# A third logit bank, padding written after the counts, and a new order in two stages of an attention and mixture-of-experts kernel

## The diff under test

Four things change. The query-major logits get a bank for each of their three units (`ASK`), bank 7 among them, and TensorE waits for the maxima of the same unit one head earlier; what was in bank 7 moves to `TURN` and `BACK`, the q projection from r 11 to 12 and the v projection from r 12 to 14, and `x3_sum` stands ahead of the maxima in step r 12. `xg` is no longer filled with padding in full: each expert gets one padding tile behind its last row (`pad_ends`), once the counts are known, and the spare tiles are filled at the start. In the first stage TensorE makes keys and values ahead of turning the second norm, VectorE does `router_1` behind the first norm, and GpSimd's scatter is split around the two rstds. In the last stage both sums of a batch stand ahead of `last_shift` of the one before.

```diff
...
         idle = sb("idle", [P, NT])
+        ends_i = sb("ends_i", [P, E], U32)
         late, more = sb("late", [P, C]), sb("more", [P, C])
...
         bank = [ctx.enter_context(nc.psum_tensor(f"bank{k}", [P, L], F32)) for k in range(8)]
-        BACK, TURN, PV, MISC = bank[4:]
+        BACK, TURN, PV = bank[4:7]
+        ASK = [bank[0], bank[1], bank[7]]
...
         sem("kq_consts", 16)
-        for k in range(2):
-            sem(f"filled{k}", 32)
-        sem("ends_filled", 32)
+        for k in range(LAYERS):
+            sem(f"spare_filled{k}", 16)
+        sem("padded", 16 * E)
         sem("out_stored", 16)
...
         sem("counted", 1)
-        sem("table", 13)
+        sem("table", 14)
         sem("listed", 1)
...
-            def scatter(n):
+            def scatter(n, tiles=range(T)):
                 gp.wait_ge(S["slot"], at("slot", n, 4))
...
                 gp.wait_ge(S[k + "_normed"], at(k + "_normed", b, T))
-                gp.wait_ge(S[f"filled{b % 2}"], at(f"filled{b % 2}", n // 2, 32))
-                for t in range(T):
+                for t in tiles:
                     for c in range(2):
...
             for i in A_STEPS:
+                if 0 <= i - 4 < B:
+                    scatter(i - 4, range(1))
                 if 0 <= i - 2 < B:
...
                 if 0 <= i - 4 < B:
-                    scatter(i - 4)
+                    scatter(i - 4, range(1, T - 1))
                 if i + 1 < B:
                     rstd("la", i + 1)
+                if 0 <= i - 4 < B:
+                    scatter(i - 4, range(T - 1, T))
                 if i == 0:
...
-            def fill_rows(layer, m):
-                to = xgs[layer][R0:, :].rearrange("(e r) w -> e r w", e=E)[:, m * TS:(m + 1) * TS, :]
-                return to.rearrange("e (p c) w -> p e c w", c=C), pad_rows[:, SPARE:PADS, :, :]
-            def fill(layer, b):
-                n = layer * B + b
-                wait(sp, f"filled{b % 2}", n // 2, 0)
-                for m in (2 * b, 2 * b + 1):
-                    sp.dma_start(*fill_rows(layer, m)).then_inc(S[f"filled{b % 2}"], 16)
-            def fill_ends(layer):
-                wait(sp, "ends_filled", layer, 0)
-                sp.dma_start(*fill_rows(layer, NTOK // TS)).then_inc(S["ends_filled"], 16)
+            def pad_ends(layer):
+                sp.wait_ge(S["table"], at("table", layer, 1))
+                for e in range(E):
+                    r = sp.value_load(ends_i[0:1, e:e + 1], min_val=0, max_val=ROWS - TS)
+                    sp.dma_start(xgs[layer][bass.ds(r, TS), :].rearrange("(p c) w -> p c w", c=C), pad_rows[:, SPARE + e, :, :]
+                                 ).then_inc(S["padded"], 16)
+            def fill_spare(layer):
                 sp.dma_start(xgs[layer][0:R0, :].rearrange("(k p c) w -> p k c w", k=SPARE, c=C),
-                             pad_rows[:, 0:SPARE, :, :]).then_inc(S["ends_filled"], 16)
+                             pad_rows[:, 0:SPARE, :, :]).then_inc(S[f"spare_filled{layer}"], 16)
...
             def experts(layer):
+                pad_ends(layer)
                 sp.wait_ge(S["table"], at("table", layer, PER["table"]))
...
                     wait(sp, f"scattered{k}", layer * B // 2 + B // 2, 0)
-                    sp.wait_ge(S[f"filled{k}"], at(f"filled{k}", layer * B // 2 + B // 2 - 1, 32))
-                sp.wait_ge(S["ends_filled"], at("ends_filled", layer, 32))
+                sp.wait_ge(S["padded"], at("padded", layer, 16 * E))
+                sp.wait_ge(S[f"spare_filled{layer}"], 16)
                 for k in range(NX):
...
             sp.wait_ge(S["pool_const"], made["planes"])
-            for n in range(B):
-                fill(0, n)
-                if n + 4 < B:
-                    load_x(n + 4)
-            fill_ends(0)
+            for k in range(LAYERS):
+                fill_spare(k)
             for k in range(2):
...
                                  ).then_inc(S["kq_consts"], 16)
+            for n in range(4, B):
+                load_x(n)
             experts(0)
...
             load_y(2)
-            fill(1, 0)
             for s in B_STEPS:
...
                         load_y(b + 3)
-                    if r == 14:
-                        fill(1, b + 1)
-                        if b + 1 == B - 1:
-                            fill_ends(1)
                     if r == 11:
...
                     if r == 9:
-                        misc_copy(hT2[:, :], MISC, "t2_turned", "t2_copied", b + 1, ("v_mm", b, 1))
+                        misc_copy(hT2[:, :], TURN, "t2_turned", "t2_copied", b + 1, ("v_mm", b, 1))
                     if r == 10:
-                        misc_copy(k_hi, MISC, "k_mm", "k_hi", b + 1, ("kq_stored", b, 16 * 6))
-                    if r == 11:
+                        misc_copy(k_hi, TURN, "k_mm", "k_hi", b + 1, ("kq_stored", b, 16 * 6))
+                    if r == 12:
                         misc_copy(q_hi, TURN, "q_mm", "q_hi", b + 1, ("kq_stored", b, 16 * 6))
-                    if r == 12:
-                        v_copy(b + 1, MISC)
+                    if r == 14:
+                        v_copy(b + 1, BACK)
                 n = (s - LAG - 4) // 4
...
                 ve.wait_ge(S["counted"], at("counted", n, 1))
+                step(nc.vector.tensor_tensor(ends_i[:, :], bank[4][:, 0:E], region[:, :], ALU.add))
                 step(nc.vector.tensor_tensor(over[:, :, :], bank[4][:, 0:E, None].to_broadcast([P, E, NSTEP]),
...
                     ve.wait_ge(S["logit_mm"], at("logit_mm", h, u + 1))
-                    src = bank[(3 * h + u) % 2]
+                    src = ASK[u]
                     for qt, c in Q_UNIT[u].items():
...
                     table_consts()
+                if i < B:
+                    residual_terms(i)
+                    wait(ve, "xn_turned", i - 2, 1)
+                    norm("la", nrm[i % 2], x0[i % 2], i)
                 if 0 <= i - 3 < B:
...
                     router_1(i - 3, bank[7])
-                if i < B:
-                    residual_terms(i)
-                    wait(ve, "xn_turned", i - 2, 1)
-                    norm("la", nrm[i % 2], x0[i % 2], i)
                 if 0 <= i - 1 < B:
...
                     max_into_q(n)
+                if r == 12 and 0 <= b - 1 < B:
+                    x3_sum(b - 1)
                 if 0 <= s < NHEADS:
...
                     if r == 11:
-                        low_part(k_lo, MISC, k_hi, "k", b + 1)
+                        low_part(k_lo, TURN, k_hi, "k", b + 1)
                     if r == 12:
...
                 if 0 <= b - 1 < B:
-                    if r == 12:
-                        x3_sum(b - 1)
                     if r == 13:
...
                 last_combine(i, 0)
+                last_combine(i, 1)
                 last_shift(i - 1)
-                last_combine(i, 1)
                 last_stats(i)
...
                 pe.wait_ge(S["table_const"], 5)
-                pe.wait_ge(S["table"], at("table", layer, 7))
+                pe.wait_ge(S["table"], at("table", layer, 8))
                 nc.tensor.matmul(bank[4][:, 0:NT], e_mat[:, :], here[:, :], start=True, stop=True, skip_group_check=True)
...
                     pe.wait_ge(S[f"kq_loaded{n % RK}"], at(f"kq_loaded{n % RK}", n // RK, 16 * 5))
-                before_h, before_u = divmod(3 * h + u - 2, 3)
-                wait(pe, "max_done", before_h, Q_MAX[before_u])
+                wait(pe, "max_done", h - 1, Q_MAX[u])
                 for qt, c0 in Q_UNIT[u].items():
-                    ins = nc.tensor.matmul(bank[(3 * h + u) % 2][:, c0:c0 + (qt + 1) * P],
+                    ins = nc.tensor.matmul(ASK[u][:, c0:c0 + (qt + 1) * P],
                                            q_stack[:, n % RK, qt * P:(qt + 1) * P],
...
                     turn(nrm[i % 2], 0, "xn_turned", i, ("xn_ready", i, 1))
+                if i < B:
+                    kv_q(i)
                 if 0 <= i - 2 < B:
...
                     turn(H[:, i - 2, :, :], 7, "h_turned", i - 2, ("h_copied", i - 2, 1))
-                if i < B:
-                    kv_q(i)
                 if 0 <= i - 3 < B:
...
                         pe.wait_ge(S["l2_normed"], at("l2_normed", b + 1, T))
-                        turn(nrm2, 7, "t2_turned", b + 1, ("t2_copied", b + 1, 1))
+                        turn(nrm2, 5, "t2_turned", b + 1, ("t2_copied", b + 1, 1))
                     if r == 10:
-                        project(wk, b + 1, 7, "k_mm", ("k_lo", b + 1, 1))
-                    if r == 11:
+                        project(wk, b + 1, 5, "k_mm", ("k_lo", b + 1, 1))
+                    if r == 12:
                         project(wq, b + 1, 5, "q_mm", ("q_lo", b + 1, 1))
-                    if r == 12:
-                        project_v(b + 1, 7)
+                    if r == 14:
+                        project_v(b + 1, 4)
                 n = (s - LAG - 6) // 4
...
```

## What the kernel has to compute

```python
# x: (8, 512, 128) f32; 16 heads of 8; 8 experts of width 512, two chosen per token
def attn_a(x, ...):                 # linear attention, inside its own layernorm
    xn = layernorm(x) * ln_g + ln_b
    q, k, v = split(xn @ w_qkv + b_qkv)
    s = softmax(einsum('blhd,blhe->bhde', k, v), axis=-1)
    return einsum('blhd,bhde->blhe', q, s).reshape(B, L, D) @ w_out + b_out + x

def attn_b(x, Wq, Wk, Wv, Wo):      # causal softmax attention
    logits = einsum('bhqd,bhkd->bhqk', x @ Wq.T, x @ Wk.T) * Dh ** -0.5
    attn = softmax(where(causal_mask, -max, logits))
    return (attn @ (x @ Wv.T)) @ Wo.T

def ffn(h, Wr, br, W1, b1, W2, b2, ln_w, ln_b):   # top 2 of 8 experts
    vals, idx = top_k(h @ Wr.T + br, 2)
    w = softmax(vals)
    for e in range(8):
        cw = sum(w * (idx == e), axis=-1)
        out += cw[:, None] * (gelu(h @ W1[e].T + b1[e]) @ W2[e].T + b2[e])
    return layernorm(out + h) * ln_w + ln_b

x = x + attn_a(layernorm(x), ...)
x = x + ffn(layernorm(x), ...)
x = x + attn_b(layernorm(x), ...)
x = x + ffn(layernorm(x), ...)
```

## Baseline

| what | value |
|---|---|
| median of 3 runs | 1022.52 us (1022.2 to 1026.72) |
| profiled execution's own time, span | 1028.14 us, 1026.4 us |
| busy over the span: PE, DVE, ACT, POOL | 77%, 65%, 41%, 40% |
| moved by DMA | 158.55 MB, 153 GB/s over the span |

### One profiled run, no edit

The page is one execution under the profiler, slowest core; times in us unless marked ns, Lnnn a source line. Parts: engine busy times, 40 slices in busy tenths (PEclk is TensorE's granted clock), DMA queues, the critical chain, the costliest instruction groups (busy, mean ns, idle before and its releaser), DMA issues.

```text
span 1026.4 us, 19138 instructions
## 1 busy us (share of the span) xinstructions
PE 794.3 (77%) x5474; PEld 622.1 (61%) x5474; DVE 663.0 (65%) x3019; ACT 425.0 (41%) x908; POOL 415.4 (40%) x420
## 2 busy tenths in 40 slices
PE   2666641999997798888888797888998269999910
PEld 1445431999997565656556565656665259999910
DVE  3678660574553968787878878797774327555455
ACT  1333200434443265545555555555555024444422
POOL 6446674585664101013040311313031427656566
PEclk9878855999999699999999999999999579999965
DMA  2647914678775734325153433314260157787642
GB/s 64 190 149 245 331 54 132 205 231 256 235 222 170 206 104 146 104 73 172 48 169 103 139 112 126 125 49 161 63 191 9 61 171 223 227 250 234 209 139 82
DMA packets 113832, 158.55 MB, mean 154 GB/s; under 512 B 12673, under 2 KB 84353, under 8 KB 113729
## 3 DMA queue, kind: packets, MB, share of 16 engines
q1 hardware_dynamic: 93408, 92.27, 29.4%
q10 hardware_dynamic: 11232, 46.17, 14.9%
q0 software_dynamic: 9088, 18.89, 5.3%
HBM read 84.83 MB, written 72.45 MB: 153 GB/s over the span
## 4 chain that ended last, share of the span: by engine, by line
PE 58%; DVE 22%; issue 11%; POOL 5%; DMA 1%; ACT 1%; SPq 1%; DVEq 0%; ACTq 0%; POOLq 0%
PE bank L1395 13%; PE bank L1404 13%; DVE masked L1156 8%; PE bank L1476 7%; PE bank L1449 6%; PE bank L1461 4%; PE bank L1306 3%; PE bank L1314 2%; PE bank L1386 2%; POOL xg L373 2%; DVE H L863 2%; PE bank L1347 2%; DVE l_st L847 1%; PE bank L1433 1%; PE bank L1465 1%
## 5 line engine op out<-in xcount | busy, mean ns | idle before, releaser
L1156 DVE CUSTOM_DVE_ANT_0 masked<-bank,mask 128x512 bf16<-128x512 f32 (+3 forms) x512 | 223.3, 487 | 90.6 <-PE bank L1449 90.3
L689 ACT ACTIVATE arena<-bank 128x512 f32<-128x512 f32 (+1 forms) x392 | 204.0, 528 | 181.3 <-PE bank L1465 143.3
L1449 PE MATMUL bank<-k_alone,q_stack 128*128 128x512 f32 (+3 forms) x512 | 176.9, 389 | 50.4 <-DVE hmax L1156 36.7
L689 ACT ACTIVATE scratch<-bank,arena 128x256 f32<-128x256 f32 x312 | 122.7, 474 | 160.2 <-PE bank L1395 151.8
L373 POOL DMA_INDIRECT xg<-H,slot x128 | 124.3, 971 | 91.5 <-DVE slot L959 54.7
L1404 PEld LDWEIGHTS bank<-arena,scratch 128*128 128x128 f32 x1248 | 151.3, 192 | 3.9
L1461 PE MATMUL bank<-q_stack,k_alone 128*128 128x512 f32 (+3 forms) x512 | 150.3, 335 | 2.3 <-ACT arena L689 2.3
L1404 PE MATMUL bank<-arena,scratch 128*128 128x128 f32 x1248 | 151.6, 275 | 0.0
L1395 PE MATMUL bank<-arena 128*128 128x256 f32 x624 | 150.4, 385 | 0.0
L1449 PEld LDWEIGHTS bank<-k_alone,q_stack 128*128 128x128 f32 x512 | 91.6, 199 | 74.9 <-DVE hmax L1156 62.5
L382 POOL DMA_INDIRECT yg<-arena,dest x104 | 101.1, 972 | 84.3 <-DVE row_share L1035 64.3
(11 more groups left out here) (197 smaller groups left out, 1095.0 us busy)
## 6 DMA issues: line engine op xcount, KB each, us to landing
arena<-in_experts ACTq DMA_DIRECT2D x78, 578.0 KB
xg<-pad_rows SPq DMA_DIRECT2D x34, 1056.0 KB, 13.3
arena<-xg SPq DMA_DIRECT2D x78, 132.0 KB
q_stack<-q_rows SPq DMA_DIRECT2D x32, 256.0 KB, 2.7
k_alone<-k_rows SPq DMA_DIRECT2D x128, 64.0 KB, 2.6
yl<-yg SPq DMA_DIRECT2D x24, 256.0 KB, 6.2
k_rows<-parts SPq DMA_DIRECT2D x24, 256.0 KB, 2.5
q_rows<-parts SPq DMA_DIRECT2D x24, 256.0 KB, 2.5
```

Of the source, the lines that this page charges most:

```text
L689: return nc.scalar.activation(out_, in_, fn, **kw).then_inc(S[name], 1)
L1156: nc.vector.tensor_tensor_reduce(out=masked[:, done[0] % 2, 0:m], in0=src[:, c:c + m], in1=mask[:, L - m:L], scale=1.0, scalar=NEG, op0=AL ...
L1449: ins = nc.tensor.matmul(bank[(3 * h + u) % 2][:, c0:c0 + (qt + 1) * P], q_stack[:, n % RK, qt * P:(qt + 1) * P], k_alone[:, n % RK, h % 4 ...
```

## Expected

Attention was bound by TensorE and VectorE waiting for each other, the first stage's limit would be GpSimd, and GpSimd set the tail. Sum: 1022.5 - 16 (attention) - 12 (first stage) + 1 (padding) = 995.5, rounded to 995 us; range 978 to 1013.

## On the chip

The edit saved 1.5% of the run time.

The changed kernel took 1009.68 us (median of 4 runs, 1008.41 to 1011.0), the kernel before 1024.62 us (median of 4 runs, 1022.2 to 1027.4). The ratio is 0.9853, with a 95% interval of 0.9818 to 0.9889: 1.5% faster. The forecast was 995 us, with a range of 978 to 1013. The kernel before comes in two lengths with no change to it: of 19 executions beside the first experiments, 9 took 1021.1 to 1023.1 us at a mean granted clock of 0.913 to 0.915, and 10 took 1025.9 to 1030.4 us at 0.905 to 0.909; the profiled execution, 1028.14 us at 0.906, is of the second kind.

A forecast was written before the change was run, and what follows sets the result against it.

The forecast's parts named there:

- Attention: Attention b, about 340 to 800 us: 25 us gained by the third bank less 9 us for the q projection, net 16.
- both terms of that sum: Attention b: 25 us of TensorE's waits removed by the third bank, against 9 us of new waits for the q projection.
- the new wait for the q projection's bank: Attention b: TensorE waits for a ScalarE copy and a VectorE subtraction, 1.3 us in each of 7 batches, 9 us.
- The first stage: First stage: some 2.5 us a turn go until GpSimd is the limit; scatters end near 157 us, 12 us less.
- The argument: First stage: H's turning and router_1 stand ahead of keys and values or their norm; some 2.5 us a turn go.
- the 93 us of work counted for them: First stage, GpSimd: 64 scatters at 1.26 us with nine rstds of 1.0 to 1.7 us, against a run of 102 us.
- The padding: Behind the counts: eight writes take about 9 us beside the last scatters, which take as long; 1 us in layer 1.
- the estimate of 9 us: Padding: eight writes take about 9 us, as SyncE issued seven similar loads in 7.62 us.
- the early writes were off the path: Padding: the early writes did not lie on the path; no gain was counted for them.
- The last sums: End of the kernel: the new order of the sums changes nothing, as GpSimd sets the tail; 0 us counted.

The follow-up runs named there:

- the first experiments: The first four follow-up kernels: third bank alone, padding alone, the two orders alone, changed kernel with ScalarE's copy first; the kernel before took 1025.88 us beside them.

## Afterwards

### Why the prediction was right in its range and wrong in its parts

The main cause of the measured 1.5% is the third bank for the query-major logits. With it alone the kernel took 1004.03 us against 1025.88 for the kernel before (ratio 0.9803, 95% interval 0.9748 to 0.9857), and the stretch of first experts and attention took 622.4 us against 641.4. The traces of those two kernels also differ by 7.5 us in the first stage, which the bank leaves alone; that part is no gain of the bank. In all kernels without the bank the stretch with attention takes 640.7 to 643.0 us, in all with it 617.3 to 625.3 us. The Trainium skill, Perfetto Trace Analysis, section "Matmuls", asks for independent groups of matmuls to rotate through PSUM banks, so that the reads of one overlap the next; the traces agree, with 36.7 us of waits for maxima down to 3.6.

Attention was forecast 16 us shorter and came out 16.7 us shorter. Counted as waits, both terms of that sum were too small. The forecast took 25 us, 60% of the 41.4 us that TensorE waited for maxima and for the sum X; 37.8 us went. It took 9 us for the new wait for the q projection's bank; the trace has 11.6 us for it in 7 waits, 5.0 us for another wait on the same bank, and 2.6 us more for the router's slots, 19.2 us in all. That the difference came out right is thus in part luck; counted as time, the terms were nearer. Undone alone, by another bank for the q projection, that sharing gave back 7.4 us, as part of the wait returned as a wait for maxima (3.6 to 7.9 us), so the sharing cost 7.4 us against the forecast 9, and without it the stretch is 24.1 us shorter than in the kernel before, against the forecast 25. With the slots computed ahead of the maxima, the 10.7 us of waits for them gave 4.1 us. So with three banks VectorE's work comes close behind: a wait taken from TensorE is worth 0.4 to 0.6 of its row in these two runs.

The first stage was forecast 12 us shorter and stayed: 172.2 and 172.4 us. This is the step that failed. The argument was that turning H and router_1, taken from ahead of keys and values, save 2.5 us a turn until GpSimd is the limit, so that the scatters begin 6 us earlier and end near 157 us (the 93 us of work counted for them would even give 154.5). They began 3.6 us earlier and ended at 170.3 us, 0.6 us later than before: a turn, between the second and the seventh rstd of the second norm, took 15.6 us in place of 14.9. The argument read the programs of TensorE and VectorE and left out ScalarE's, where the copy of the turned norm stood behind the ratio and the exponential, which both need what VectorE now does later. TensorE's wait for the first norm fell from 4.1 to 2.6 us, but ahead of keys and values, where it had not waited before, it now waited 2.1 to 2.6 us for that copy in each turn from the fourth on. With the copy moved to the front of ScalarE's turn, the scatters took 96 us and ended at 156.4, the first load came at 158.6 us, 13.9 us earlier, and the kernel took 994.22 us (ratio 0.9686, 0.9631 to 0.9741). How much of this is the order and how much the clock is not separated. The mean granted clock of TensorE from 40 to 125 us was 0.86 with the copy in front and 0.75 in the changed kernel; the old order of this stage, which took 172.2 us at 0.79, took 164.7 us at 0.86 in the kernel with the third bank alone. Between the two traces at 0.86 the new order with the copy in front gives 6.2 us, about half of the forecast 12.

The padding was forecast to cost 1 us in the second layer and cost 2.2 to 2.4: from the first of the last scatters to the first load the changed kernel takes 15.5 us, the old padding 12.8 to 13.1. The eight writes were issued in 8.26 us, near the estimate of 9 us, and beside the scatters, as said. What was mis-sized is the end. They started 0.5 us behind the first scatter, and a write landed 5.1 us (median) after its issue, where a tile load landed after 2.1. The last thing that SyncE waited for ahead of the loads was the padding writes in the changed kernel, for 5.7 us, and the scatters in the kernel before. That the early writes were off the path was right: with the new padding alone, 35 MB less moved and the kernel was no faster (ratio 1.0035, 1.0003 to 1.0066).

The last sums were forecast to change nothing, because GpSimd sets the tail. They gave 3.6 us; every kernel with the new order takes 44.2 to 44.4 us there, every one without 47.3 to 48.0. The loop was not GpSimd alone, but rstd, shift, sum, statistics and rstd again across two engines. GpSimd shows it as idle time before each rstd; first the kernel before, then the changed kernel:

```profile
1000.91 1.39 POOL L362 TENSOR_TENSOR z_rs<-z_ve,minus_half 128x4 f32<-128x4 f32 x1 [0.48 <-DVE z_ve L853]
...
1003.61 1.69 POOL L426 TENSOR_TENSOR X<-arena,X 128x512 f32<-128x512 f32 x1
...
1005.76 1.39 POOL L362 TENSOR_TENSOR z_rs<-z_ve,minus_half 128x4 f32<-128x4 f32 x1 [0.46 <-DVE z_ve L853]
```

```profile
985.40 1.39 POOL L365 TENSOR_TENSOR z_rs<-z_ve,minus_half 128x4 f32<-128x4 f32 x1 [0.15 <-DVE z_ve L849]
...
988.10 1.26 POOL L428 TENSOR_TENSOR X<-arena,X 128x512 f32<-128x512 f32 x1
...
989.52 1.39 POOL L365 TENSOR_TENSOR z_rs<-z_ve,minus_half 128x4 f32<-128x4 f32 x1 [0.15 <-DVE z_ve L849]
```

A turn was 4.85 us and is 4.12: the second sum, 0.68 us of VectorE, left the loop. GpSimd's own work fell with it, from 4.33 to 3.91 us a turn, as its last addition takes 1.26 us in place of 1.69; the second sum no longer runs beside it. At its old length GpSimd's work alone would have held the turn above 4.3 us. With both changes of order alone the time of the whole did not change (ratio 1.0007, 0.9984 to 1.0031), although its last stretch was 3.8 us shorter; what took this back is not settled. The ten runs of that kernel all show a mean granted clock of 0.904 to 0.907, those of the kernel before beside it 0.905 to 0.915.

The miss of 14.7 us against the likeliest time is 12.2 us of the first stage and 1.4 us of the padding, less 3.6 us of the last sums and 0.7 us of attention. The other 5.4 us are no step of the sum: the kernel before took 1024.62 us in place of the 1022.5 that the forecast counted from (2.1 us), the profiled executions, from which these stretches are taken, differ by 17.7 us and the medians by 14.9 (2.8 us), and 0.5 us were rounded off. That the time lies in the range of 978 to 1013 us owes something to luck: without the 3.6 us of the last sums, which nobody forecast, it would have been 1013.3.

Of the four changes only the bank and the order of the last sums gained. The kernel with the third bank alone took 1001.54 to 1006.41 us in its four runs, the changed kernel 1008.41 to 1011.0. In the traces 7.7 us of that difference lie in the first stage and 2.6 us behind the padding, against 3.5 us from the last sums. The ratios to the kernel before, 0.9803 and 0.9853, have intervals that overlap, and no run separates the first stage's new order from its clock.

### What to carry to other kernels

When work is moved out of a loop that runs over several engines, write down the order of every engine that the loop passes, and look for the one whose program still waits for the moved work ahead of what the loop needs. A bank freed for a deeper queue is paid for by what has to share another bank: price each new reader that the next writer must wait for. Do not count a removed wait in full where a second engine is close behind: with TensorE busy for 92% and VectorE for 82%, about half of it showed in the time.

### What the runs showed of the hardware

The granted clock can fall inside attention, though TensorE is busy for most of it. In the kernel before it stood at 1.00 from 360 to 780 us, although TensorE had waits of up to 1.6 us. In the changed kernel TensorE is idle for 2.06 us ahead of 450.06 us, waiting for the slots, and these two rows follow (busy times as above, then the clock):

```profile
450.00:452.00 2.00, 1.94 (x13) 1.60 (x13) 1.84 (x7) 0.60 (x1) 0.92 (x1) 0.84 0.00 0
452.00:454.00 2.00, 2.00 (x9) 1.43 (x9) 2.00 (x12) 0.95 (x2) 0.00 (x0) 0.50 0.15 14
```

0.50 is 1.2 GHz, 1.00 is 2.4 GHz. The Trainium skill, TensorE: Matmul & The Clock Gate, section "What's actually happening", knows these two levels alone and lets the engine's recent activity choose; the rows agree, as 0.84 is a mean over both levels and the 0.50 follows an idle time. Not every idle time has this effect: in the kernel before TensorE is idle for most of the same 2 us, and the clock stays:

```profile
452.00:454.00 2.00, 0.42 (x5) 0.46 (x5) 1.83 (x13) 0.00 (x0) 0.59 (x1) 1.00 0.00 0
```

The mean clock from 400 to 700 us is 0.97 in the changed kernel. The third bank is not needed for it: with two banks and only the two changes of order the clock was 0.54 from 456 to 458 us, behind a wait of 1.61 us that ended at 454.23. What this costs was not separated: with the slots' wait gone the clock was 0.98 from 400 to 700 us.

In the first stage the clock differs more between kernels. These are keys and values of one turn, first in the kernel with the third bank alone, then in the changed kernel:

```profile
96.43 2.41 PE L1315 MATMUL bank<-wqkv,arena 128*128 128x256 f32 x8
```

```profile
102.84 3.78 PE L1311 MATMUL bank<-wqkv,arena 128*128 128x256 f32 x8 [2.27 <-ACT arena L685]
```

The changed kernel pays 3.78 us in every one of its last five turns, each after an idle time of 2.1 to 2.6 us; the kernel before 2.74 to 3.62 us; the kernel with the third bank alone, with the same first stage as before, 2.4 us in each of them, and a first stage 7.5 us shorter. The mean granted clock from 40 to 125 us is 0.75, 0.79 and 0.86 in this order. So the same program can have two lengths of this stage, and the first stages of two kernels are compared by their waits and not by their ends alone. The idle time just before does not decide it: with ScalarE's copy in front, the last five of these groups each came after 0.87 us of idle time, and they took 2.00 to 3.78 us.

In the last sums a tiny VectorE operation takes eight times as long beside GpSimd. These are two rows of the kernel before, the first with GpSimd idle, the second while GpSimd multiplies z by the weights:

```profile
988.81 0.15 DVE L1127 SCALAR_TENSOR_TENSOR less_mean<-z_mv,z_rs 128x4 f32<-128x4 f32 x1
...
1002.33 1.22 DVE L1127 SCALAR_TENSOR_TENSOR less_mean<-z_mv,z_rs 128x4 f32<-128x4 f32 x1 [0.91 <-POOL z_rs L362]
```

The GpSimd operation beside it ran from 1002.28 to 1003.53 us, and the small one ended at 1003.55. The Trainium skill, SBUF — State Buffer, section "SBUF: two separate sides", says that a VectorE operation with two SBUF inputs and a GpSimd operation that reads SBUF exclude each other for a whole instruction. The rows agree, and so does GpSimd's addition of 1.69 us above: it began 0.13 us behind a VectorE sum with two SBUF inputs (1003.48 to 1004.16 us), and takes 1.26 us where no such sum runs. No run tried it alone. The 1.22 us of the small operation are on the loop of the last sums, once a turn.
